# Fourier layer on one core: forward stage without loops, the group mean kept in SBUF, subtractions inside the statistics' chain, mixed modes in five stores

### Which function is being tuned?

```python
def _fno_layer(x, w1_re, w1_im, w2_re, w2_im, conv_w, conv_b, gn_w, gn_b):   # x: 16 x 64 x 256 x 256, float32
    w1 = w1_re + 1j * w1_im
    w2 = w2_re + 1j * w2_im
    x_ft = jnp.fft.rfft2(x, axes=(-2, -1))
    top = jnp.einsum('bixy,ioxy->boxy', x_ft[:, :, :MX, :MY], w1)            # MX = MY = 16
    bot = jnp.einsum('bixy,ioxy->boxy', x_ft[:, :, H - MX:, :MY], w2)
    out_ft = jnp.zeros((B, C, H, W // 2 + 1), dtype=x_ft.dtype)
    out_ft = out_ft.at[:, :, :MX, :MY].set(top)
    out_ft = out_ft.at[:, :, H - MX:, :MY].set(bot)
    x_spec = jnp.fft.irfft2(out_ft, s=(H, W), axes=(-2, -1))
    x_loc = jnp.einsum('oi,bixy->boxy', conv_w, x) + conv_b[None, :, None, None]
    h = jax.nn.gelu(x_spec + x_loc + x, approximate=False)
    g = h.reshape(B, GROUPS, C // GROUPS, H, W)                              # GROUPS = 32
    mu = g.mean(axis=(2, 3, 4), keepdims=True)
    var = g.var(axis=(2, 3, 4), keepdims=True)
    g = (g - mu) / jnp.sqrt(var + EPS)
    h = g.reshape(B, C, H, W)
    return h * gn_w[None, :, None, None] + gn_b[None, :, None, None]
```

### What was edited?

The loops over images of the forward stage are written out on all four engines. The mixed modes get another layout in device memory, and 32 stores (eight for each eight slots) become five, after 8, 16, 24, 28 and 32 slots; half of the first image's fetch is issued by ScalarE. The copies of the last image's modes are shared between ScalarE and VectorE, and the mixing begins when half of them are there. At the end of an image the group mean is copied to SBUF (`centre`) and used from there, and the first four subtractions (`low_parts`) of the next image stand between the operations of the chain. At the first pixels of each quarter image the channel mixing stands ahead of the wait for the row modes.

```diff
--- before.py
+++ after.py
@@ -57,7 +57,7 @@
 PIECE = 16
 PIECES = C // PIECE
 QUARTER = 4
-STORE_SLOTS = 8
+KEEP_TO = (8, 16, 24, 28, 32)
 
 TILES = HH * W // TILE
 GRP = 1024
@@ -203,9 +203,9 @@
         stats = sb("stats", [P, TILES * 4, 6])
         small = sb("small", [P, 12])
         mean_var, dev, spread = small[:, 0:2], small[:, 2:3], small[:, 3:4]
-        var_eps, rstd, scale, shift, minus_shift = (small[:, i:i + 1] for i in range(4, 9))
-
-        scratch = nc.dram_tensor("mixed_modes", [RI * B, SLOTS, JJ, HC * MY], F32).ap()
+        var_eps, rstd, scale, shift, minus_shift, centre = (small[:, i:i + 1] for i in range(4, 10))
+
+        scratch = nc.dram_tensor("mixed_modes", [QUAD, RI * B, SLOTS, C * QUARTER], F32).ap()
 
         ps_main = psum("ps_main", [P, 4, BANK])
         ps_slice = psum("ps_slice", [P, 2, BANK])
@@ -228,6 +228,7 @@
         a_cols = sem("a_cols")
         a_begun = sem("a_begun")
         a_kept = sem("a_kept")
+        a_kept_last = sem("a_kept_last")
         m_mixed = sem("m_mixed")
         m_even = sem("m_even")
         m_odd = sem("m_odd")
@@ -249,6 +250,7 @@
         modes_free = sem("modes_free")
         chain = sem("chain")
         scaled = sem("scaled")
+        centred = sem("centred")
         gm_done = sem("gm_done")
         rstd_done = sem("rstd_done")
         normed = sem("normed")
@@ -293,6 +295,26 @@
             engine.dma_start(weights[i][:, o].rearrange("p o k -> p (o k)"),
                              (w1, w2)[i].rearrange("p o x y -> p o (x y)")[:, o].rearrange("p o k -> p (o k)")
                              ).then_inc(w_in[i], 16)
+
+        def fetch_modes(engine, b, firsts=(0, 1)):
+
+            src = scratch.rearrange("q (r b) k (j n) -> r b k j q n", r=2, j=JJ)
+            for first in firsts:
+                for jj in range(JJ):
+                    for r in range(2):
+                        part = src[(r + first) % 2, bass.ds(b, 1), :, jj].rearrange("a k q n -> (a k) q n")
+                        at = jj * C + r * SLOTS
+                        engine.dma_start(raw_in_order[at:at + SLOTS, first].rearrange("p (q n) -> p q n", q=QUAD),
+                                         part).then_inc(raw_in, 16)
+
+        def kept_views(b, g, sign):
+
+            q = g * 64 + sign * QD
+            src = cols[q:q + QD, sign:sign + MX, :].rearrange("p k (r y) -> p k r y", r=RI)
+            dst = [spec[half * C + g * SET:half * C + (g + 1) * SET, sign * MX:(sign + 1) * MX]
+                   .rearrange("p k y (r b) -> p k r y b", r=RI)[:, :, :, :, bass.ds(b, 1)]
+                   .rearrange("p k r y a -> p k r (y a)") for half in range(2)]
+            return src, dst
 
         def quarter(slot, q):
 
@@ -337,7 +359,7 @@
                     load_tile(b, t)
 
             load_image(0, SLOTS_A)
-            with sp.Fori(0, (B - 1) // TURN_A) as i:
+            for i in range(0, (B - 1) // TURN_A):
                 for j in range(TURN_A):
                     load_image((i, j), 0)
 
@@ -355,35 +377,21 @@
             sp.wait_ge(a_modes, B)
             load_weights(sp, 1, 2)
 
-            def keep_mixed(first):
-
-                slots = slice(first, first + STORE_SLOTS)
-                sp.wait_ge(m_even, 2 * slots.stop)
-                sp.wait_ge(m_odd, 2 * slots.stop)
-                for q in range(QUAD):
-                    n = QUARTER * HC
-                    for jj in range(JJ):
-                        sp.dma_start(scratch[:, slots, jj, q * n:(q + 1) * n],
-                                     mixed[q * MODE:(q + 1) * MODE, slots, jj * n:(jj + 1) * n]).then_inc(m_out, 16)
-
-            for first in range(0, SLOTS, STORE_SLOTS):
-                keep_mixed(first)
-                if first + STORE_SLOTS == MX:
+            def keep_mixed(first, end):
+
+                sp.wait_ge(m_even, 2 * end)
+                sp.wait_ge(m_odd, 2 * end)
+                sp.dma_start(scratch[:, :, first:end].rearrange("q m k n -> (q m) k n"),
+                             mixed[:, first:end]).then_inc(m_out, 16)
+
+            for first, end in zip((0, *KEEP_TO), KEEP_TO):
+                keep_mixed(first, end)
+                if end == MX:
                     for t in range(NX):
                         load(0, t)
 
-            def fetch_modes(b):
-
-                src = scratch.rearrange("(r b) k j n -> r b k j n", r=2)
-                for first in range(2):
-                    for jj in range(JJ):
-                        for r in range(2):
-                            part = src[(r + first) % 2, bass.ds(b, 1), :, jj].rearrange("a k n -> (a k) n")
-                            at = jj * C + r * SLOTS
-                            sp.dma_start(raw_in_order[at:at + SLOTS, first], part).then_inc(raw_in, 16)
-
-            sp.wait_ge(m_out, 16 * QUAD * JJ * SLOTS // STORE_SLOTS)
-            fetch_modes(0)
+            sp.wait_ge(m_out, 16 * len(KEEP_TO))
+            fetch_modes(sp, 0, (0,))
 
 
             def store(b, t):
@@ -401,7 +409,7 @@
                 load(0, t)
                 if t == 2 * NX:
                     sp.wait_ge(permuted, 2)
-                    fetch_modes(1)
+                    fetch_modes(sp, 1)
             for t in range(NX):
                 load(1, t)
 
@@ -419,7 +427,7 @@
                     n = at_ring(b, 0)[0]
                     sp.wait_ge(permuted, 2 * (n + 2))
                     sp.sem_inc(sp_turn, 1)
-                    fetch_modes(n + 2)
+                    fetch_modes(sp, n + 2)
                 for t in range(TILES):
                     store(b, t)
                     if t >= BEHIND:
@@ -481,7 +489,7 @@
             sums_over_h(0, range(TURNS, A_TILES))
             pe.wait_ge(setup_done, 5)
 
-            with pe.Fori(0, (B - 1) // TURN_A) as i:
+            for i in range(0, (B - 1) // TURN_A):
                 for j in range(TURN_A):
                     sums_over_h((i, j), range(1))
                     sums_over_w(at_slot((i, j), 0)[0] - 1)
@@ -489,8 +497,10 @@
             sums_over_w(B - 1)
 
 
-            pe.wait_ge(a_kept, B * COPIES)
             for slot in range(SLOTS):
+                if slot % MX == 0:
+                    pe.wait_ge(a_kept, (B - 1) * COPIES + COPIES // 4 * (slot // MX + 1))
+                    pe.wait_ge(a_kept_last, COPIES // 4 * (slot // MX + 1))
                 i, xx = (0, slot) if slot < MX else (1, SLOTS - 1 - slot)
                 if xx == (0, MX - 1)[i]:
                     pe.wait_ge(w_in[i], 16 * PIECES)
@@ -541,17 +551,25 @@
                 sl = g // (2 * SL_TILES)
                 b, r, uses = at_ring(image, g // 2)
                 if halves[0] == 0:
-                    if g % (2 * SL_TILES) == 0:
-                        pe.wait_ge(copied, 2 * JJ * (SL * b + sl + 1))
                     if g % 2 == 0:
                         pe.wait_ge(ring_in[r], 16 * (uses + 1))
                     if not at_start(GROUPS_B * b + g - 1):
                         pe.wait_ge(gelu, GROUPS_B * b + g - 1)
+                new_rows = g % (2 * SL_TILES) == 0
+
+                def mixed_channels(k):
+                    o = g % 2 * GRP + k * BANK
+                    pe.matmul(ps_main[:, 2 * (g % 2) + k, :], mix[:], ring[r][:, o:o + BANK], start=True, stop=True,
+                              skip_group_check=True)
+
+                if new_rows:
+                    for k in halves:
+                        mixed_channels(k)
+                    pe.wait_ge(copied, 2 * JJ * (SL * b + sl + 1))
                 for k in halves:
-                    o = g % 2 * GRP + k * BANK
                     bank = ps_main[:, 2 * (g % 2) + k, :]
-                    pe.matmul(bank, mix[:], ring[r][:, o:o + BANK], start=True, stop=True,
-                              skip_group_check=True)
+                    if not new_rows:
+                        mixed_channels(k)
                     for a in range(2):
                         row = (g * GRP + k * BANK) // W + a - sl * SL_ROWS
                         mm = pe.matmul(bank[:, a * W:(a + 1) * W], rows[sl % 2][:, row, :],
@@ -588,30 +606,23 @@
 
         @block.scalar
         def _(act):
-            def keep_cols(b):
+            def keep_cols(b, sets):
 
                 act.wait_ge(a_cols, (b + 1) * COLS)
-                for g in range(SETS):
-                    for sign in range(2):
-                        q = g * 64 + sign * QD
-                        src = cols[q:q + QD, sign:sign + MX, :].rearrange("p k (r y) -> p k r y", r=RI)
-                        for half in range(2):
-                            dst = spec[half * C + g * SET:half * C + (g + 1) * SET, sign * MX:(sign + 1) * MX]
-                            dst = dst.rearrange("p k y (r b) -> p k r y b", r=RI)[:, :, :, :, bass.ds(b, 1)]
-                            dst = dst.rearrange("p k r y a -> p k r (y a)")
-                            if half == 0:
-                                nc.scalar.copy(dst, src).then_inc(a_kept, 1)
-                            else:
```

(45 more changed lines are left out.)

### What does the profiler show before the change?

The page is one execution under the profiler, slowest core; times in us unless marked ns, Lnnn a source line. Parts: engine busy times, 40 slices in busy tenths (PEclk is TensorE's granted clock), DMA queues, the critical chain, the costliest instruction groups (busy, mean ns, idle before and its releaser), DMA issues. The chain is left out here.

```text
span 2250.8 us, 31382 instructions
## 1 busy us (share of the span) xinstructions
PE 1919.0 (85%) x11844; PEld 1068.6 (47%) x11844; DVE 1564.4 (70%) x2196; ACT 1246.9 (55%) x1477; POOL 586.4 (26%) x306
## 2 busy tenths in 40 slices
PE   6877877787786499999999999999999998999991
PEld 2333433333333455555555555555555555555550
DVE  2433443343342568988988988989889889889883
ACT  0211131121113467778777877777787777777773
POOL 0000000000000044434434434444344334344420
PEclk9999999999997799999999999999999999999995
DMA  9999999999998752999999999999999999999897
GB/s 385 408 410 381 408 387 408 405 381 409 376 408 335 249 219 100 410 366 386 396 369 410 388 369 426 362 372 420 361 389 399 360 402 391 349 427 359 369 412 323
DMA packets 161121, 837.66 MB, mean 372 GB/s; under 512 B 15569, under 2 KB 24657, under 8 KB 94417
## 3 DMA queue, kind: packets, MB, share of 16 engines
q1 hardware_dynamic: 160112, 823.08, 91.7%
q10 hardware_dynamic: 864, 12.58, 1.3%
HBM read 562.97 MB, written 272.63 MB: 371 GB/s over the span
## 5 line engine op out<-in xcount | busy, mean ns | idle before, releaser
L553 PE MATMUL ps_main<-head,mix 128*128 128x512 f32 x1664 | 890.0, 617 | 40.5 <-DMA head<-in_x 17.6
L557 PE MATMUL ps_main<-idft_w,row_modes 128*128 128x256 f32 x2048 | 838.6, 492 | 0.0
L557 PEld LDWEIGHTS ps_main<-idft_w,row_modes 128*128 128x128 f32 x2048 | 396.4, 194 | 511.9 <-issue 511.9
L763 DVE BATCH_NORM_STATS2 stats<-head 128x6 f32<-128x512 f32 x832 | 521.0, 682 | 90.7 <-ACT head L663 88.5
L663 ACT ACTIVATE head<-ps_main,params 128x1024 f32<-128x1024 f32 x416 | 460.5, 1115 | 205.0 <-PE ps_main L557 202.4
L825 POOL CAST row_modes<-row_modes 32x2048 fp32r<-32x2048 f32 x128 | 243.1, 1899 | 1131.5 <-ACT row_modes L639 1115.0
L603 ACT COPY spec<-cols 32x512 f32 (+1 forms) x64 | 68.9, 1077 | 560.3 <-DVE cols L707 559.2
L739 DVE TENSOR_TENSOR row_modes<-ps_slice,row_modes 32x512 fp32r<-32x512 f32 x512 | 352.7, 689 | 27.0 <-ACT row_modes L639 9.4
L639 ACT CAST row_modes<-ps_slice 32x512 fp32r<-32x512 f32 x512 | 308.8, 603 | 101.8 <-PE ps_slice L524 92.5
L829 POOL CAST row_modes<-row_modes 32x2048 fp32r<-32x2048 f32 x128 | 286.6, 2239 | 249.4 <-DVE row_modes L739 240.0
L455 PE MATMUL ps_slice<-head,dft_h 64*64 64x512 f32 x2048 | 254.0, 624 | 82.7 <-DMA head<-in_x 60.7
(11 more groups left out here) (50 smaller groups left out, 874.8 us busy)
## 6 DMA issues: line engine op xcount, KB each, us to landing
head<-in_x SPq DMA_DIRECT2D x464, 1024.0 KB, 10.7
out<-head SPq DMA_DIRECT2D x208, 1024.0 KB, 12.3
tail<-in_x SPq DMA_DIRECT2D x48, 1024.0 KB, 12.2
out<-tail SPq DMA_DIRECT2D x48, 1024.0 KB, 12.3
head<-in_w ACTq DMA_DIRECT2D x6, 2048.0 KB, 11.3
modes<-mixed_modes SPq DMA_DIRECT2D x128, 64.0 KB, 6.0
head<-in_w SPq DMA_DIRECT2D x2, 2048.0 KB, 12.9
mixed_modes<-spec SPq DMA_DIRECT2D x32, 128.0 KB, 3.0
```

Of the source, the lines that this page charges most:

```text
L553: pe.matmul(bank, mix[:], ring[r][:, o:o + BANK], start=True, stop=True, skip_group_check=True)
L557: mm = pe.matmul(bank[:, a * W:(a + 1) * W], rows[sl % 2][:, row, :], idft_w[:], start=False, stop=True, skip_group_check=True)
L763: nc.vector.bn_stats(stats[:, 2 * g + k, :], ring[r][:, o:o + BANK]).then_inc(bn, 1)
```

### What were the times without the change?

| | before |
|---|---|
| time, median of 3 runs | 2250.73 us (2248.01 to 2251.32) |
| time of the profiled execution, and its span | 2252.57 us, 2250.8 us |
| TensorE busy | 1919.0 us (85%) |
| VectorE busy | 1564.4 us (70%) |
| ScalarE busy | 1246.9 us (55%) |
| GpSimd busy | 586.4 us (26%) |
| mean granted TensorE clock | 0.944 |
| DMA, mean | 372 GB/s, 837.66 MB |
| DMA, 0 to 720 us | 394 GB/s |
| one image of the pixel stage, 1402 to 1489 us | TensorE busy 82.9, VectorE 78.9, ScalarE 66.6, GpSimd 37.0 of 87 us; DMA share 0.96 |

### Faster or slower?

The edit saved 0.83% of the run time.

| | before | after |
|---|---|---|
| time, median of 6 runs each | 2247.94 us (2246.36 to 2251.32) | 2231.43 us (2226.46 to 2239.37) |
| ratio, 95% interval | | 0.9917 [0.9901, 0.9934] |
| profiled execution: time, span | 2252.57 us, 2250.8 us | 2226.46 us, 2224.7 us |
| mean granted TensorE clock | 0.944 | 0.962 |
| VectorE busy | 1564.4 us | 1608.3 us |

The changed kernel is 0.8% faster, 16.5 us in the medians. Between the two profiled executions it is 26 us, as the one of before is slower than all six of its runs and the one of after the fastest of its six. The ratio comes from the single runs, so it is not exactly the quotient of the two medians. The last two rows of the table say where the gain lies: all of it stands ahead of the first aggregation (27.8 us earlier); an image of the pixel stage takes as long as before.

What follows compares the result with a forecast made beforehand. Bounds taken: loads in the forward stage, a serial path in mixing, TensorE (82 of 87 us) and DMA (0.96) in the pixel stage. 15 + 4.5 + 11 + 1 + 41 = 72.5 us off, so 2178 us, range 2145 to 2213.

Steps and rivals of the forecast that it cites:

- The forward stage written out, 15 us: Forward stage, bound by loads: writing out every image removes TensorE's four waits for issue, 15.7 us, taken as 15 us.
- The copies of the last image shared out, 4.5 us: Before the first mixing matmul, TensorE stood 10.7 us, mostly for ScalarE's copies; half go to VectorE: 4.5 us less.
- Five stores instead of 32, and a fetch issued by two engines, 11 us: End of mixing: 16 last stores issued over 17.7 us; fewer stores and a fetch from two engines end about 11 us earlier.
- The channel mixing ahead of the wait for rows, 1 us: First pixels: first matmuls placed ahead of the row wait gain 1 us.
- The mean in SBUF, 1.7 us per image: Image boundary: shift took 1.94 us with mean in PSUM; mean in SBUF takes some 1.7 us off VectorE.
- The boundary, 2.9 us in 14 images, 41 us: Pixel stage: TensorE's 1.70 us wait goes, clock dip about 3 us more; DMA leaves room for 2.9 us per image.
- 1.7 and 2.5 were summed: Boundary, VectorE: 1.7 us from the mean in SBUF, some 2.5 us from subtractions filling waits of the chain.
- DMA as the limit and the fetches: Pixel stage: DMA, 0.96 busy, limits the gain; 512-byte fetches cost some us per image, within 2.9; slower, 0.03.

### Why was the prediction wrong: the gain of the start was right, that of the pixel stage was taken back by casts beside the normalizations?

The prediction was 2178 us (2145 to 2213); the median is 2231.43, a gain of 16.5 us where 72.5 were summed: 31.5 from the forward stage, the mixing stage and the first pixels, and 41 from the boundaries of the images.

**Main cause.** The start gained 26 us (the kernel with the start alone changed has a ratio of 0.9885; in the profiles it is 27.8 us) and the pixel stage nothing (88.4 us per image, 88.5 before). At each boundary of two images a fixed sequence sets the pace: the chain of small operations that ends an image's statistics, with the shift as its last one, then normalizations on VectorE, the first stores, and then loads into the slots that these stores free. The change filled waits of the chain with the subtractions and spared TensorE its wait of 1.70 us, but it also released GpSimd's casts (its copies of the row modes) earlier, right beside the shift and the first normalizations. Of the first three normalizations two then took 2.9 us instead of 1.33, and the shift still took 1.73 instead of 0.22. The fourth store was issued 21.3 us after the start of the aggregation, the chain's first operation; before it was 21.0, and with the casts cut to one row of 32 it was 16.7. TensorE arrived early and waited for loads: 45.0 us for tiles of `head` in the whole span against 17.6. With the same casts held until three normalizations are done, nothing else changed, the kernel took 2181.67 us, a ratio of 0.9691 instead of 0.9917: about 51 us.

**The forward stage written out, 15 us: right.** In the kernel with the start alone changed, putting the loops back on the four engines took it from 2227.35 us to 2243.17, 16 us (some 6 us either way by the intervals). Between the kernel before and the changed one the last sums over columns begin 13.2 us earlier (708.66 and 695.42 us).

**The copies of the last image shared out, 4.5 us: too small.** TensorE's wait ahead of the mixing fell from 10.66 to 4.23 us, 6.4 us; the mixing starts when half the modes are kept. Another 1.7 us came with the clock and stood in no term: the engine's sums before that wait took 4.10 us at a granted clock of 1.00, and 5.79 at 0.71 before.

**Five stores instead of 32, and a fetch issued by two engines, 11 us: half of it came.** From the first mixing matmul to the first inverse over the rows it was 52.2 us before and 46.7 after, 5.5 less. The prediction went by the 17.7 us of issue and had no term for the landing. But the stores are now 1 MB and 0.5 MB each, behind four loads of 1 MB; in the stretch from 725 to 750 us they took 12.2 and 9.3 us to land (median), where pieces of 128 KB had taken 3.1, and the fetch left at 744.2 us, 8.6 us after the last store.

**The channel mixing ahead of the wait for rows, 1 us: right.** From the first inverse over the rows to the first aggregation 99.3 us became 98.3. Up to there this is the only edit of the pixel stage at work: the four kernels profiled without it take 98.6 to 99.3 us for this stretch, the four with it 97.9 to 98.3, 0.8 less in the mean. Together these four terms came to 27.8 us in the profiles, where 31.5 were summed.

**The mean in SBUF, 1.7 us per image: wrong.** The prediction put the 1.94 us of the shift, a 128x1 operation, on its operand in PSUM, and had no term for GpSimd's casts. With the mean in SBUF the shift took 1.73 us. With the mean in PSUM and the casts beside it cut to one row it took 0.28 us, and with the mean in SBUF and whole casts held back 0.22. It waited for GpSimd. The rows of before already showed it: the shift went from 1410.88 to 1412.82 us, and a cast from 1410.92 to 1412.80, while the shift of the last image, with its mean in PSUM too and no cast beside it, took 0.23 us:

```profile
1410.88 1.94 DVE L779 SCALAR_TENSOR_TENSOR small<-small,ps_extra,params 128x1 f32<-128x1 f32 x1
1410.92 1.88 POOL L825 CAST row_modes<-row_modes 32x2048 fp32r<-32x2048 f32 x1 [0.27 <-POOL small L816]
...
2206.82 0.23 DVE L779 SCALAR_TENSOR_TENSOR small<-small,ps_extra,params 128x1 f32<-128x1 f32 x1
```

The Trainium skill, page "SBUF — State Buffer", section "Who interferes with whom", says that VectorE and GpSimd share one pair of ports as an exclusive lock. A VectorE operation with two SBUF inputs (as the shift has) contends with a GpSimd operation that reads SBUF, and one in a two-port mode, which tensor_scalar (the normalization) can enter, contends with GpSimd too: whoever issues first has the pair for the whole operation, and the other waits. The trace agrees: shift 1.73 us beside a cast and 0.22 without, normalizations 2.9 and 1.33, and a cast of 1.88 us alone takes 3.00 where a normalization was first. Who issued first is not always the one with the earlier recorded start: the shift of before began 0.04 us ahead of its cast and waited.

**The boundary, 2.9 us in 14 images, 41 us: this is the step that failed.** The prediction let the 1.70 us for which TensorE waited, and the slow clock behind them, go and counted them as time. Both shrank: the wait to 1.14 us, the clock over 5 us behind them from 0.58 to 1.00 at the boundary that starts at 1405.55 us (1380.10 after the change), and its mean from image 1 to 14 from 0.96 to 0.99. Yet an image took 88.4 us, 88.5 before. They were slack: the loads came at the pace of the stores, and these at the pace of VectorE's normalizations. The path to ask for was from the start of the chain to the fourth store. The moved subtractions and a shift that does not wait take 4.3 us off it: that much it lost with the casts out of the way, and 1.7 and 2.5 were summed. The casts put 4.6 us back: 1.5 on the shift and 1.6 and 1.5 on two normalizations. Over five kernels the image follows this path: 21.0 us to the fourth store and 88.5 per image before, 21.3 and 88.4 as changed, 19.3 and 87.3 with the start alone changed and the casts cut, 17.4 and 85.5 as changed with the casts held back, 16.7 and 85.2 with them cut. So the 2.9 us were the right size for a kernel whose casts keep out of VectorE's way, and it took one more wait to get them.

**DMA as the limit and the fetches: in part.** The DMA was busy 0.96 per image, but it has a hole at each boundary, so its volume was not the bound: with the cut casts the same bytes moved at 400 GB/s instead of 386. There its share is 0.99 and an image takes 3.2 us less, so the room that the DMA left was about the 2.9 us taken. The fetches in 512-byte pieces were given some us per image, without a row for it. With all but the first fetch in runs of 2 KB the ratio is 0.9918, with pieces of 512 bytes 0.9917: in the changed kernel this cost did not exist.

What stays open: the profiled execution is the fastest of six, and others took up to 13 us more; no trace shows one of those. How much the pixel-stage edits together cost (a ratio of 0.9917 against 0.9885 without them, intervals that just touch) is not settled. Side by side on one chip the changed kernel with fetches of 2 KB took 2232.97 to 2235.55 us and the one with the start alone changed 2225.94 to 2227.74; of the 6.5 us between their medians 3.7 stand ahead of the first aggregation in the two profiles. That the fourth store is what the loads wait for is read from the order of SyncE's queue and from the five kernels above; no run moved that store alone.

### What carries over to other kernels?

When a small operation takes eight times what its twin takes elsewhere in the same trace, look for what runs beside it on the other engine before blaming its operand. Before counting a removed wait as time, follow the buffers round: which transfer starts next, and what releases it. And when work moves earlier, ask what it releases and what that will then run beside; a wait of one line on the engine off the path was worth more here than the whole change.

### What did the runs show of the hardware?

- The recorded time of a VectorE operation holds its wait for GpSimd: a 128x1 operation shows 1.73 to 1.94 us beside a cast of 1.88 us, and 0.22 to 0.28 with no cast or one of a single row. The wait is counted as busy time: the same 130 normalizations of `head` were busy 174.4 us before and 210.5 in the changed kernel, and VectorE's busy time rose from 1564.4 to 1608.3 us.
- The wait can fall on either engine: the cast of 32x2048 took 1.88 us alone and 2.94 to 3.00 us where a normalization had begun just before it. Statistics (L784, 0.68 us) and subtractions with one operand in PSUM (L760, 0.69 us) kept their times beside casts. The recorded starts do not tell who waits: in the changed kernel a normalization began 0.10 us before a cast at each of 14 boundaries, and at 13 the cast waited (3.00 us), while at one (1299.02 us) the normalization did (3.08 us, the cast 1.89).
- The loop over three images a turn made TensorE stand for issue four times, 15.4 us in total and 3.9 at most, and near those places the DMA rate fell (in the kernel before, 50 us stretches of 372 to 386 GB/s among ones of 405 to 409).
- In the kernel before TensorE stood idle for 1.70 us at each of 14 boundaries, and each time the granted clock then fell to half (0.58 over 5 us, from 1425 to 1430 us). In the changed kernel, with 1.14 us idle there, it fell at 4 of the 14; the later wait for a load, up to 5.3 us, was followed by a fall at 7 of them, and where it was 3.12 us (at 1409.84 us) by none.
